# Loading the edge arrays of a graph network's prepare stage straight from the inputs, with the order check first and the mask and attribute copies awaited in the next stage

**Profile.** The page is one execution under the profiler, slowest core; times in us unless marked ns, Lnnn a source line. Parts: engine busy times, 40 slices in busy tenths (PEclk is TensorE's granted clock), DMA queues, the critical chain, the costliest instruction groups (busy, mean ns, idle before and its releaser), DMA issues. The chain is left out here.

```text
span 2803.9 us, 35960 instructions
## 1 busy us (share of the span) xinstructions
PE 1926.8 (69%) x8621; PEld 1175.0 (42%) x8621; DVE 2179.0 (78%) x4431; ACT 1139.3 (41%) x2999; POOL 2011.4 (72%) x1778
## 2 busy tenths in 40 slices
PE   2687886999999688888884777777774445666200
PEld 1566664444444223222232767677674222332100
DVE  2899896788887699999995888888885999787300
ACT  0445453555555566666661343333332112222100
POOL 0777773777776666667655888888886777788787
PEclk9988787999999799999996555555555555555555
DMA  5344443222221211111111333333333763122222
GB/s 178 108 127 126 127 126 89 57 58 61 66 64 43 48 38 42 43 43 48 44 40 32 44 48 44 49 44 49 45 47 73 235 229 112 19 8 12 14 15 15
DMA packets 186567, 189.91 MB, mean 68 GB/s; under 512 B 115137, under 2 KB 125641, under 8 KB 186205
## 3 DMA queue, kind: packets, MB, share of 16 engines
q1 hardware_dynamic: 86137, 136.78, 15.7%
q0 software_dynamic: 100352, 52.39, 15.6%
HBM read 115.05 MB, written 83.20 MB: 71 GB/s over the span
## 5 line engine op out<-in xcount | busy, mean ns | idle before, releaser
L1327 DVE SCALAR_TENSOR_TENSOR l_z<-l_types,relcol,bank 128x2048 f32<-128x2048 f32 x196 | 454.1, 2338 | 15.6 <-PE bank L1451 13.8
L1428 PE MATMUL bank<-l_z,l_wrel 128*64 128x512 f32 x1568 | 382.1, 609 | 94.2 <-DVE l_z L1327 91.2
L1725 PE MATMUL bank<-l_v,l_equal 128*128 128x65 f32 x1568 | 346.0, 419 | 50.2 <-DVE l_equal L1591 26.4
L1563 POOL DMA_INDIRECT sum_table<-l_sums,l_add_ring x196 | 310.3, 1583 | 83.4 <-issue 58.2
L1725 PEld LDWEIGHTS bank<-l_v,l_equal 128*128 128x128 f32 x1568 | 338.2, 332 | 67.9 <-issue 67.9
L676 POOL DMA_INDIRECT out_dram<-slots,last_idx x196 | 306.0, 1561 | 66.4 <-issue 64.6
L671 POOL DMA_INDIRECT slots<-in_x_dram,src_idx x196 | 207.9, 1061 | 168.1 <-issue 127.9
L676 POOL DMA_INDIRECT x_table<-slots,last_idx x196 | 194.9, 994 | 137.8 <-DVE slots L1358 86.0
L676 POOL DMA_INDIRECT x_table<-l_x,last_idx x196 | 202.6, 1034 | 82.4 <-issue 54.4
L671 POOL DMA_INDIRECT slots<-sum_table,src_back x196 | 207.4, 1058 | 65.7 <-issue 53.6
L671 POOL DMA_INDIRECT slots<-x_table,src_back x196 | 200.3, 1022 | 59.6 <-issue 56.2
(11 more groups left out here) (275 smaller groups left out, 4554.0 us busy)
## 6 DMA issues: line engine op xcount, KB each, us to landing
x_table<-res SPq DMA_DIRECT2D x96, 256.0 KB
sum_table<-l_zeros SPq DMA_DIRECT2D x49, 292.5 KB
l_types<-type_row SPq DMA_DIRECT2D x49, 256.0 KB, 3.4
l_key_row<-src_row SPq DMA_DIRECT2D x49, 256.0 KB, 3.9
l_node_sums<-sum_table SPq DMA_DIRECT2D x16, 780.0 KB, 6.1
rows<-in_x_dram SPq DMA_DIRECT2D x48, 256.0 KB
l_outs<-x_table SPq DMA_DIRECT2D x16, 768.0 KB, 8.1
out_dram<-l_outs SPq DMA_DIRECT2D x16, 768.0 KB, 4.0
```

The source lines that it names most:

```text
L1327: vec.scalar_tensor_tensor(out=z[:, n % 2], in0=types[:, g.buf], scalar=k.relcol[:, n * WIDE:n * WIDE + 1], in1=k.bank[g.buf][:, :].unsque ...
L1428: pe.matmul(k.bank[3 + g.buf][at:at + D, :], wrel[:, n, :], z[:, n // WIDE % 2, n % WIDE, :], start=n < 2, stop=n >= PAIRS - 2).then_inc(z ...
L1563: pool.indirect_dma_start(k.sum_table[:, :], bass.IndirectOffsetOnAxis(ap=add_ring[:, g.buf, t:t + 1], axis=0), sums[:, g.buf, t, :], None ...
L1725: mm = pe.matmul(k.bank[5 * g.buf][:, t * (D + 1):(t + 1) * (D + 1)], equal[:, u, t * P:(t + 1) * P], v[:, u, :], start=u == 0, stop=u == ...
```

**Old kernel.**

| what | before |
|---|---|
| median of 3 runs | 2799.59 us (2796.8 to 2802.58) |
| the profiled execution's own time | 2806.77 us |
| its span in the profile | 2803.9 us |
| busy: PE / DVE / ACT / POOL | 69% / 78% / 41% / 72% |
| mean granted clock of TensorE | 0.736 of full speed |

**Reference program.**

```python
h = jnp.maximum(_layernorm(x, axis=-1), 0.0)
x = x + _L0_gnn_ref(h, edge_attr_32, edge_index, ...)   # message MLP, segment sum over dst, update MLP
h = jnp.maximum(_layernorm(x, axis=-1), 0.0)
x = x + _L1_gnn_ref(h, src, dst, edge_type_32, ...)     # one matrix per edge type, mean over dst
h = jnp.maximum(_layernorm(x, axis=-1), 0.0)
x = x + _L2_gnn_ref(h, src, dst, 50000)                 # attention: softmax over the edges of one src
h = jnp.maximum(_layernorm(x, axis=-1), 0.0)
x = x + _L3_gnn_ref(h, src, dst, 50000, ...)            # linear, mean over dst, layer norm
```

```python
dst = jnp.minimum((50000 * jax.random.uniform(jax.random.fold_in(_gk, 3), (25000,)) ** 2.0).astype(jnp.int32), 49999)
_o = jnp.argsort(dst, stable=True)
src = src[_o]
dst = dst[_o]
```

**Change tried.** Five squares are loaded from the input arrays directly, in 16 transfers, with the padding set by memsets; the copies of dst, src and type into padded DRAM arrays are made only in the branch for unsorted edges. The count of falls comes first in TensorE's stream, the splitting of the biases later in VectorE's. The attribute copy is issued after the weights. Its wait and that for the mask stand at the end of dense's SyncE stream.

```diff
+        k.same_in, k.attr_copied = sem("same_in"), sem("attr_copied")
...
+        FULL = EDGES // P - ROWS
+        REST = EDGES % P
+
+        def load_square(sp, to, edges, shift, loaded):
+
+            lead = max(0, -shift)
+            if lead:
+                sp.dma_start(to[0:1, 0, lead:], edges[0:P - lead].unsqueeze(0)).then_inc(loaded, 16)
+            sp.dma_start(to[lead:ROWS, 0, :], edges[lead * P + shift:ROWS * P + shift].rearrange("(q f) -> q f", f=P)).then_inc(loaded, 16)
+            sp.dma_start(to[0:FULL, 1, :], edges[ROWS * P + shift:(ROWS + FULL) * P + shift].rearrange("(q f) -> q f", f=P)
+                         ).then_inc(loaded, 16)
+            sp.dma_start(to[FULL:FULL + 1, 1, 0:REST - shift], edges[EDGES - REST + shift:EDGES].unsqueeze(0)).then_inc(loaded, 16)
...
-                sp.dma_start(k.dst_s[1:1 + EDGES, 0].rearrange("(a b) -> a b", a=200),
-                             k.dst.rearrange("(a b) -> a b", a=200)).then_inc(copied, 16)
-                sp.wait_ge(pads, 6)
-                sp.dma_start(k.dst_s[0:1, :].rearrange("a b -> b a"), dst_pad[:, 0:1]).then_inc(copied, 16)
-                sp.dma_start(k.dst_s[1 + EDGES:SLOTS + 2, :].rearrange("a b -> b a"),
-                             dst_pad[:, 1:PAD + 2]).then_inc(copied, 16)
-                sp.dma_start(k.src_s[0:EDGES, 0].rearrange("(a b) -> a b", a=200),
-                             k.src.rearrange("(a b) -> a b", a=200)).then_inc(copied, 16)
-                sp.dma_start(k.typ_s[0:EDGES, 0].rearrange("(a b) -> a b", a=200),
-                             k.etype.rearrange("(a b) -> a b", a=200)).then_inc(copied, 16)
-                sp.dma_start(k.src_s[EDGES:SLOTS, :].rearrange("a b -> b a"), src_pad[:, :]).then_inc(copied, 16)
-                sp.dma_start(k.typ_s[EDGES:SLOTS, :].rearrange("a b -> b a"), zero_pad[:, :]).then_inc(copied, 16)
-                sp.dma_start(k.attr_s[0:EDGES, :].rearrange("(a b) d -> a (b d)", a=200),
-                             k.attr.rearrange("(a b) d -> a (b d)", a=200)).then_inc(copied, 16)
-                sp.dma_start(k.attr_s[EDGES:SLOTS, :], zero_attr[:, :]).then_inc(copied, 16)
-                sp.wait_ge(copied, 9 * 16)
-                sp.dma_start(cur_i[:, :, :], square(k.dst_s, 1)).then_inc(order_in, 16)
-                sp.dma_start(prev_i[:, :, :], square(k.dst_s, 0)).then_inc(order_in, 16)
+                sp.wait_ge(pads, 7)
+                for to, shift, loaded in ((cur_i, 0, order_in), (prev_i, -1, order_in), (next_i, 1, arrays_in)):
+                    load_square(sp, to, k.dst, shift, loaded)
+                load_square(sp, src_i, k.src, 0, arrays_in)
+                load_square(sp, typ_i, k.etype, 0, arrays_in)
 
                 sp.dma_start(bias_left[:, 0, :], k.b_u2.partition_broadcast(BIAS_ROWS)).then_inc(bias_in, 16)
                 sp.dma_start(bias_left[:, 1, :], k.b_rel.partition_broadcast(BIAS_ROWS)).then_inc(bias_in, 16)
...
                 for to, frm in loads:
                     sp.dma_start(to, frm).then_inc(weights_in, 16)
-
-
+                sp.dma_start(k.attr_s[0:EDGES, :].rearrange("(a b) d -> a (b d)", a=200),
+                             k.attr.rearrange("(a b) d -> a (b d)", a=200)).then_inc(k.attr_copied, 16)
+                sp.dma_start(k.attr_s[EDGES:SLOTS, :], zero_attr[:, :]).then_inc(k.attr_copied, 16)
+
+
+                sp.wait_ge(filled, 6)
                 sp.wait_ge(flag_ready, 1)
                 unsorted = sp.value_load(flag[0:1, 0:1], min_val=0, max_val=SLOTS)
                 with sp.If(unsorted > 0):
+                    sp.dma_start(k.dst_s[1:1 + EDGES, 0].rearrange("(a b) -> a b", a=200),
...
+                    sp.wait_ge(copied, 7 * 16)
+                    sp.wait_ge(k.attr_copied, 32)
+                    sp.wait_ge(arrays_in, 9 * 16)
                     sp.dma_start(wide.bitcast(I32), k.dst_s[1:1 + SLOTS, 0].partition_broadcast(P)).then_inc(wide_in, 16)
...
                     sp.wait_ge(back, 64)
-
-
-                sp.dma_start(cur_i[:, :, :], square(k.dst_s, 1)).then_inc(arrays_in, 16)
-                sp.dma_start(prev_i[:, :, :], square(k.dst_s, 0)).then_inc(arrays_in, 16)
-                sp.dma_start(next_i[:, :, :], square(k.dst_s, 2)).then_inc(arrays_in, 16)
-                sp.dma_start(src_i[:, :, :], square(k.src_s)).then_inc(arrays_in, 16)
-                sp.dma_start(typ_i[:, :, :], square(k.typ_s)).then_inc(arrays_in, 16)
+                    sp.dma_start(cur_i[:, :, :], square(k.dst_s, 1)).then_inc(reloaded, 16)
...
+                    sp.dma_start(typ_i[:, :, :], square(k.typ_s)).then_inc(reloaded, 16)
+
                 sp.wait_ge(arrays_v, 6)
                 sp.dma_start(k.same_row[:].rearrange("(a q f) -> q a f", a=2, f=P), same_t[:, :, :]).then_inc(rows_out, 16)
                 sp.dma_start(k.type_row[:].rearrange("(a q f) -> q a f", a=2, f=P), typf[:, :, :]).then_inc(rows_out, 16)
@@ -416,13 +433,12 @@
                 sp.dma_start(k.rel_rows[:, :], rel).then_inc(rel_out, 16)
                 sp.wait_ge(rel_out, 16)
                 sp.wait_ge(rows_out, 32)
-                sp.dma_start(k.same[:, :], k.same_row[:].partition_broadcast(P)).then_inc(same_in, 16)
+                sp.dma_start(k.same[:, :], k.same_row[:].partition_broadcast(P)).then_inc(k.same_in, 16)
                 sp.wait_ge(flipped, 7)
                 sp.dma_start(k.src_row[:].rearrange("(a q f) -> q a f", a=2, f=P), src_rows[:, :, :]).then_inc(rows_out, 16)
                 sp.dma_start(k.more_row[:].rearrange("(a q f) -> q a f", a=2, f=P), more_rows[:, :, :]).then_inc(rows_out, 16)
                 sp.wait_ge(rows_out, 64)
                 sp.wait_ge(weights_in, 16 * len(loads))
-                sp.wait_ge(same_in, 16)
 
...
             @block.tensor
             def _(pe):
+                pe.wait_ge(order_v, 5)
+                pe.matmul(k.bank[4][0:1, 0:1], falls_sum[:, :], ones_col[0:ROWS, :],
+                          start=True, stop=True).then_inc(falls_added, 1)
                 pe.wait_ge(coeff_in, 32)
                 for c in range(8):
                     if c >= 4:
                         pe.wait_ge(rel_copied, c - 3)
                     pe.matmul(k.bank[c % 4][0:RELS, :], coeff[:, :], basis_t[:, c * 512:(c + 1) * 512],
                               start=True, stop=True).then_inc(rel_mm, 1)
-                pe.wait_ge(order_v, 5)
-                pe.matmul(k.bank[4][0:1, 0:1], falls_sum[:, :], ones_col[0:ROWS, :],
-                          start=True, stop=True).then_inc(falls_added, 1)
                 pe.wait_ge(consts, 7)
                 pe.wait_ge(arrays_v, 10)
...
             @block.vector
             def _(vec):
+                for a, value in ((cur_i, NODES), (prev_i, NODES), (next_i, NODES), (src_i, NODES), (typ_i, 0)):
+                    vec.memset(a[96:ROWS, 1, :], value).then_inc(filled, 1)
+                vec.wait_ge(filled, 5)
+                vec.memset(prev_i[0:1, 0, 0:1], -1).then_inc(pads, 1)
+                vec.memset(next_i[96:ROWS, 1, P - 1:P], -1).then_inc(pads, 1)
                 vec.memset(zero_attr[:, :], 0.0).then_inc(pads, 1)
                 vec.memset(zero_pad[:, :], 0).then_inc(pads, 1)
                 vec.memset(src_pad[:, :], NODES).then_inc(pads, 1)
                 vec.memset(dst_pad[:, 0:PAD + 2], NODES).then_inc(pads, 1)
                 vec.memset(k.wself[:, :], 0.0).then_inc(pads, 1)
-                vec.wait_ge(pads, 5)
-                vec.memset(dst_pad[:, 0:PAD + 2:PAD + 1], -1).then_inc(pads, 1)
+                vec.wait_ge(pads, 7)
+                vec.memset(dst_pad[:, 0:PAD + 2:PAD + 1], -1).then_inc(filled, 1)
                 vec.memset(ones_col[:, :], 1.0).then_inc(order_v, 1)
...
 
-                vec.wait_ge(bias_in, 48)
-                for n in range(3):
-                    vec.wait_ge(bias_v, 3 + 5 * n)
-                    vec.tensor_copy(bias_part[:, :, :], bias_left[:, :, :]).then_inc(bias_v, 1)
...
-
-                vec.wait_ge(order_in, 32)
+                vec.wait_ge(order_in, 7 * 16)
                 vec.tensor_copy(cur[:, :, :], cur_i[:, :, :]).then_inc(order_v, 1)
                 vec.tensor_copy(prev[:, :, :], prev_i[:, :, :]).then_inc(order_v, 1)
...
-
-                vec.wait_ge(arrays_in, 5 * 16)
+                    vec.wait_ge(reloaded, 5 * 16)
+
+                vec.wait_ge(arrays_in, 9 * 16)
                 vec.tensor_copy(cur[:, :, :], cur_i[:, :, :]).then_inc(arrays_v, 1)
...
                 vec.scalar_tensor_tensor(out=scat[:, :, :], in0=nxt[:, :, :], scalar=float(FAR), in1=cur[:, :, :],
                                          op0=ALU.mult, op1=ALU.add).then_inc(arrays_v, 1)
+                vec.wait_ge(bias_in, 48)
+                for n in range(3):
+                    vec.wait_ge(bias_v, 3 + 5 * n)
+                    vec.tensor_copy(bias_part[:, :, :], bias_left[:, :, :]).then_inc(bias_v, 1)
...
```

(44 more changed lines are left out.)

**Estimate beforehand.** Prepare was taken as a serial chain before dense, bound neither by bytes nor by one engine. Mask issue at about 34 us plus 19.4 starts dense near 53.4, 17 us earlier: 2799.6 - 17 = 2782.6 us; predicted 2782.5, range 2772 to 2791.

**Effect.** Change in run time: -0.38%.

The changed kernel took 2789.45 us (median of 6 runs, 2785.03 to 2792.04) beside 2799.74 us for the kernel before (6 runs). The ratio is 0.9962, 95% interval 0.9951 to 0.9973: faster by 10.3 us, about 0.4%. Forecast were 2782.5 us, a gain of 17 us. The profiled execution took 2792.04 us, its span was 2790.3 us, the mean granted clock of TensorE 0.737.

A forecast was written before the change was run, and what follows sets the result against it.

The forecast's parts named there:

- What set the end of prepare: In prepare: basis load, relation matmuls, their store and mask form the limiting chain; mask issued at about 34 us instead of 51.03.
- When the basis goes out: SyncE's queue in prepare: 20 issues ahead at about 0.4 us, from near 2 us; basis near 10.5 us instead of 19.96.
- Dropping the copies and moving the attribute copy: SyncE in prepare: removes the 11.4 us wait for copies into padded DRAM arrays, of which the attributes land last.
- The check first and no second load: In prepare: removes the 10.5 us flag wait, late because its tiny matmul stands behind 13.85 us of relation matmuls.
- The mask landing during dense: End of prepare: the 5.3 us mask wait moves into dense, but row stores land with the mask; 19.4 us stay.
- The shift reaches the end: Dense to kernel end: stages follow one another, so dense's 17 us earlier start reaches the end, giving 2782.6 us.
- The forecast way to a slower kernel: In dense: TensorE's granted clock falls below 0.85, stretching roughly 400 us by 6%, 24 us, to 2807 us; slower 0.04.

**Why the prediction was right in direction and 7 us too high in the gain.**

The main cause of the gain is that prepare ends 9.5 us earlier: dense's first load goes out at 60.90 us instead of 70.43, and the median falls by 10.3 us (2799.74 to 2789.45). Most of these 9.5 us, 7.8, were saved between the end of the relation matmuls and the store of the relation matrices, where the late order check and the second load of the arrays had stood. The forecast was 2782.5 us, 17 us less than before; the measured time lies near the upper end of its range (2772 to 2791). The part of the expected gain that is missing went into the new loads of the edge arrays, whose 97-row transfers ran at 21 GB/s and a DMA share of 0.07, about one engine of 16; with these cut into 96 rows and 1, dense began at 54.63 us and the kernel took 2783.86 us.

**What set the end of prepare: right.** The forecast named the chain of basis load, relation matmuls, their store and the mask. It held term by term: the basis needed 5.0 us to land (4.8 forecast), the matmuls 13.85 us, from their end to the mask's issue passed 4.5 us (4.6 forecast), and from the mask's issue to dense's first load 19.33 us (19.4 forecast).

**When the basis goes out: wrong, and the whole miss.** The forecast took 20 issues at about 0.4 us, from a start near 2 us, which adds up to 10.0, and put the basis near 10.5 us. It went out at 18.15, 7.65 us later. The mask followed at 41.57 (34 forecast) and dense at 60.90 (53.4 forecast), both about 7.5 us late. The 16 edge loads took SyncE 14.1 us (2.48 to 16.55), where the rate of the forecast gives 6.4. The price of an issue had been read from the basis load, which found room in the queue. Six transfers of 97 rows were drained by about one engine, 2.4 us each, and the issues behind them waited. A further 0.5 us is the start: SyncE's first load waited 1.7 us for VectorE's memsets and went out at 2.48 us instead of near 2. Cutting the 97 rows brought the basis to 11.93 us and dense to 54.63, with six issues more; leaving out the short transfers that end each square, on which most stalls were seen, only moved the stalls to other issues and left the basis at 17.90.

**Dropping the copies and moving the attribute copy: little as built.** The 11.4 us wait for the copies went, but the new loads took nearly the same time, and the relation matmuls began 1.54 us earlier (23.21 instead of 24.75). With the 97 rows cut they began at 16.98 us, 7.8 us earlier than in the kernel before, so the step is worth that much once its loads do not stall.

**The check first and no second load: right, and most of what arrived.** From the end of the relation matmuls to the store of the relations it was 8.5 us before (24.75 + 13.85 = 38.60 to 47.08) and 0.7 after (23.21 + 13.85 = 37.06 to 37.72), a difference of 7.8 us; with the 1.54 us it makes 9.4 of the 9.5 us. With the check put back behind the matmuls, and the second load still gone, dense began at 64.66 us: 3.8 us were lost, and 5.8 stayed from the dropped second load and the earlier basis. No run kept the second load with the check first, so how much the early check alone would have brought stays open.

**The mask landing during dense: right that it brings nothing.** The forecast expected the two row stores that prepare still awaits to land with the mask. With the wait for the mask put back at the end of prepare, the time from the mask's issue to dense's first load was 19.34 us, against 19.33 in the changed kernel. In the changed kernel the mask landed near 59.9 us and the wait for the row stores, issued behind it on the same queue, ended near 60.3.

**The shift reaches the end: right.** From the start of layer 0 to the end of the span it took 2323.8 us before and 2324.7 after. The forecast way to a slower kernel, a lower granted clock in dense, did not come: the stretch from 300 to 400 us had 0.90 after and 0.85 before, in one execution each.

**What to carry to other kernels.**

Before pricing a load by the length of an issue, look at how its rows divide: here halves of 97 rows ran at 21 GB/s, on about one DMA engine, where whole squares of 98 outer rows had run at 172 GB/s, and 96 rows plus 1 removed the stall at the cost of one more issue each. A stall in the issuing queue can show on a transfer behind the slow one, as it did here when the short transfers were left out and the long issues moved to others, so leave the suspected one out before blaming it. Moving a wait into a later stage gained nothing here, because something that was still awaited had been queued behind the same transfer.

**What the runs showed of the hardware that was not expected.**

A transfer of 97 rows of 512 bytes took about 2.4 us (worked out from 21 GB/s), at a DMA share of 0.07, about one engine of the 16. SyncE issued the first two of the six without a long issue; from the third on, five issues took 1.8 to 2.4 us each, one on that third transfer and four on short transfers behind.

The length of dense went with the clock that TensorE was granted in it, a mean between its two levels, 1.2 GHz (0.5) and 2.4 GHz (1.0). Windows from dense's first load to the start of layer 0, of the kernel before, of the changed one and of the one with 96 rows and 1:

```profile
70.00:480.00 410.00, 320.29 (x1862) 241.36 (x1862) 355.43 (x637) 194.34 (x393) 278.19 (x288) 0.86 0.40 117
```

```profile
61.00:465.00 404.00, 313.51 (x1862) 235.71 (x1862) 355.44 (x637) 194.44 (x393) 278.10 (x288) 0.87 0.38 119
```

```profile
55.00:454.00 399.00, 304.64 (x1862) 229.15 (x1862) 354.88 (x637) 193.87 (x393) 278.48 (x288) 0.89 0.40 120
```

The same 1,862 matmul records are busy for 320.29, 313.51 and 304.64 us at a granted clock of 0.86, 0.87 and 0.89, VectorE's busy time stays within 0.6 us, and dense lasts 410, 404 and 399 us. Three more executions fit: 404 us at 0.87 without the short transfers, 400 us at 0.90 with the mask's wait put back, 407 us at 0.86 with the check put back. So single executions differ by several us from dense alone. That the grant causes the difference in length is not shown, and what sets it from one execution to the next was not tried.
